# Identity matmuls into free PSUM banks at the stage boundaries of a two-layer decoder

### Which function is being tuned?

```python
x = x + _L0_attn_ref(_layernorm(x, axis=-1), ...)
x = x + _L0_xattn_ref(_layernorm(x, axis=-1), ctx_1024, ctx_1024, ...)
x = x + _L0_ffn_ref(_layernorm(x, axis=-1), ...)
x = x + _L1_attn_ref(_layernorm(x, axis=-1), ...)
x = x + _L1_xattn_ref(_layernorm(x, axis=-1), ctx_1024, ctx_1024, ...)
x = x + _L1_ffn_ref(_layernorm(x, axis=-1), ...)
return x
```

### What was edited?

A helper `keep_going(pe, n, bank)` issues n matmuls of the float32 identity by itself, 128 x 128, into a PSUM bank that nothing else uses at that point; the results are not read. It signals nothing and waits for nothing. It is called at thirteen places, in the loops in some cases.

```diff
--- before.py
+++ after.py
@@ -814,6 +814,11 @@
                                        rows[:, j, k * P:(k + 1) * P], ident[:])
             ins.then_inc(done.sem, 1)
 
+        def keep_going(pe, n, bank):
+
+            for _ in range(n):
+                pe.matmul(ps[:, bank, 0:P], ident[:], ident[:], start=True, stop=True)
+
         def pe_context(pe, layer):
             for m in range(KC):
                 for k in range(KC):
@@ -941,6 +946,8 @@
                     scores(i, U, 1)
                 if layer == 0 and here(i + 2):
                     project_prev(i + 2)
+                if layer == 0 and i == -1:
+                    keep_going(pe, 18, 1)
                 if layer == 0 and here(i + 1):
                     pe_turn_in(pe, layer, i + 1)
                 if layer == 1 and here(i + 1):
@@ -949,11 +956,15 @@
                     turn_probs(U, 0)
                 if layer == 0 and here(i + 1):
                     queries(U + 1)
+                if i == NP:
+                    keep_going(pe, 8, 0)
                 if here(i - 1):
                     pe.wait_ge(x_no.sem, x_no.upto(U - 1))
                     out_rows(oT, xw["o"], OUT, x_wo)
                 if here(i - 2):
                     turn_out(i - 2, U - 2)
+                if i == NP:
+                    keep_going(pe, 10, 0)
                 if layer == 0 and i == NP + 1:
                     pe_bias(pe)
 
@@ -1311,7 +1322,9 @@
                     if r == 2 and not last:
                         turn(e + 1, 1 - s)
 
+            keep_going(pe, 28, 4)
             turn(0, 0, 0, FIRST)
+            keep_going(pe, 4, 4)
             expert(0, 0, first=True)
             expert(1, 1)
             with pe.Fori(1, E // 2 - 1) as i:
@@ -1610,9 +1623,13 @@
                     ins = pe.matmul(ps[:, 6, 0:D], oTR[:, m, :], woR[:, m, :], start=(m == 0), stop=(m == KC - 1))
                 ins.then_inc(e_y.sem, 1)
 
+            keep_going(pe, 20, TURN)
             pe.wait_ge(e_w, 3)
             pe.wait_ge(x_cr.sem, x_cr.upto(1))
+            keep_going(pe, 20, TURN)
             for i in range(-2, NT):
+                if i == 0:
+                    keep_going(pe, 6, TURN)
                 if on(i):
                     scores(i)
                 if on(i + 1):
@@ -1622,6 +1639,8 @@
                 if on(i + 1):
                     if on(i):
                         update(i)
+                    if i == -1:
+                        keep_going(pe, 7, TURN)
                     turn_qk(i + 1)
                 if on(i + 2):
                     turn(i + 2)
@@ -2212,6 +2231,7 @@
 
             for s_ in (a_xt, a_r, a_vs):
                 pe.wait_ge(s_.sem, s_.upto(NP - 1))
+            keep_going(pe, 12, 4)
 
             def scores(n, sl, t):
 
@@ -2301,8 +2321,10 @@
                 pe.wait_ge(h_ld[n].sem, h_ld[n].upto(0))
                 for t in range(TB):
                     scores(n, n, t)
+                    keep_going(pe, 2, 4)
                     if n == 1 and t == 4:
                         turn_max(0, 0)
+            keep_going(pe, 6, 4)
             for n in range(4):
                 head(n, n, 0, n == 0)
             with pe.Fori(1, B * H // 4 - 1) as i:
@@ -2330,6 +2352,7 @@
             pe_count(pe, STEPS + 6)
             pe_before(pe, STEPS + 7)
             pe_ids(pe, STEPS + 8, 1)
+            keep_going(pe, 18, 4)
             pe_experts1(pe)
```

### What did one profiled run look like?

How to read it: one execution, slowest core, us unless ns; L and a number is a source line. 1 busy time by engine, 2 the same in 40 slices (tenths; PEclk the granted TensorE clock), 3 DMA queues, 4 the chain that set the end, 5 groups by cost and what they waited for, 6 DMA issues and landing times. The chain is left out here.

```text
span 1782.9 us, 29275 instructions
## 1 busy us (share of the span) xinstructions
PE 1575.3 (88%) x9415; PEld 1050.6 (59%) x9416; DVE 1020.5 (57%) x2024; ACT 599.9 (34%) x1167; POOL 409.7 (23%) x839
## 2 busy tenths in 40 slices
PE   6899999999969961699999999969998938999996
PEld 5433333333346740577777777736556627999996
DVE  6778888888639967411122111168889964444443
ACT  3267777777735530111111111123336610000000
POOL 1000000000013410324222211136653312333332
PEclk9799999999989975799999999979999968999998
DMA  2112221111320120132233331110006115666664
GB/s 74 40 36 60 56 58 37 43 40 42 112 78 13 37 75 4 45 89 48 74 92 100 100 86 15 13 51 2 1 2 213 37 60 170 180 182 180 193 176 117
DMA packets 89222, 134.90 MB, mean 76 GB/s; under 512 B 17712, under 2 KB 66224, under 8 KB 88976
## 3 DMA queue, kind: packets, MB, share of 16 engines
q1 hardware_dynamic: 73968, 113.08, 20.2%
q0 software_dynamic: 15168, 20.72, 7.3%
HBM read 98.04 MB, written 20.84 MB: 67 GB/s over the span
## 5 line engine op out<-in xcount | busy, mean ns | idle before, releaser
L2111 DVE TENSOR_REDUCE mx<-ps 128x1 f32<-128x1024 f32 x256 | 306.2, 1217 | 58.6 <-PE ps L2220 58.5
L2010 ACT ACTIVATE turns_of_use<-ps 128x512 f32<-128x512 f32 x512 | 281.5, 596 | 132.1 <-PE ps L2227 130.0
L1295 PE MATMUL ps<-xTe,wide 128*128 128x320 f32 x1024 | 279.4, 435 | 1.0 <-issue 1.0
L1295 PEld LDWEIGHTS ps<-xTe,wide 128*128 128x128 f32 x1024 | 195.5, 191 | 82.1 <-issue 2.5
L1362 DVE TENSOR_TENSOR hTe<-prT,ps 128x320 f32<-128x320 f32 x128 | 62.5, 488 | 214.3 <-ACT prT L1334 209.0
L2227 PE MATMUL ps<-QS,KS 99*128 99x512 bf16 x512 | 163.7, 388 | 6.9 <-ACT turns_of_use L2010 4.7
L507 POOL TENSOR_TENSOR nv<-nv 128x2 f32<-128x2 f32 (+2 forms) x84 | 17.7, 211 | 616.4 <-DVE nv L698 612.0
L2220 PE MATMUL ps<-KS,QS 96*128 96x512 bf16 x512 | 145.1, 397 | 9.8 <-DVE mx L2111 6.9
L1452 PEld LDWEIGHTS ps<-xw_all,w1t 128*128 128x128 f32 x1248 | 145.8, 192 | 3.8 <-issue 1.0
L1452 PE MATMUL ps<-xw_all,w1t 128*128 128x128 f32 x1248 | 146.3, 276 | 1.3 <-ACT xw_all L1484 1.3
L1334 ACT ACTIVATE prT<-ps 128x320 f32<-128x320 f32 x128 | 56.0, 437 | 264.4 <-PE ps L1295 255.9
(11 more groups left out here) (313 smaller groups left out, 2139.3 us busy)
## 6 DMA issues: line engine op xcount, KB each, us to landing
w1t<-in_L_ffn_w SPq DMA_DIRECT2D x39, 1024.0 KB
wide<-in_L_ffn_gate_weight SPq DMA_DIRECT2D x8, 1024.0 KB
wide<-_L_ffn_ff_pre_act_weight SPq DMA_DIRECT2D x8, 1024.0 KB
wide<-L_ffn_ff_post_act_weight SPq DMA_DIRECT2D x8, 1024.0 KB
wide<-in_L_ffn_w SPq DMA_DIRECT2D x1, 8192.0 KB, 27.2
QS<-wide SPq DMA_DIRECT2D x192, 32.0 KB, 2.0
KS<-wide SPq DMA_DIRECT2D x192, 32.0 KB, 2.0
VS<-V_all SPq DMA_DIRECT2D x32, 128.0 KB, 2.1
```

The source lines that it names most:

```text
L1295: ins = pe.matmul(ps[:, 3 + 2 * (q % 2) + n, 0:HC], wt[:, k, f * P:f * P + P], xTe[:, k, hf * HC:hf * HC + HC], start=(k == 0), stop=(k == ...
L2010: act.activation(PT[:, q % 8, :], ps[:, 4 + q % 2, :], ACT.Exp).then_inc(h_e.sem, 1)
L2111: v.tensor_reduce(mx[:, s, t:t + 1], ps[:, 2 * (t % 2):2 * (t % 2) + 2, :], AX.XY, ALU.max).then_inc(h_rm.sem, 1)
```

### How fast was the old version?

| what | us |
|---|---|
| median of 3 runs | 1781.63 |
| profiled execution, own time | 1784.68 (span 1782.9) |
| TensorE busy | 1575.3 (88%), mean granted clock 0.942 |
| first heads, 64.87 to 74.29: 8 row maxima of VectorE | 9.42 |
| same stretch: two pieces of score matmuls (L2220 x4) | 2.17 |
| from 84.65: first transposed scores, after the wait for the maxima's DMA | granted clock 0.50 |
| drain of layer 0's context attention: idle before L900 at 638.19 | 2.37 |
| same drain: idle before L848 at 647.59, and before L879 at 652.33 | 2.50 and 0.68 |
| drain in layer 1: idle before L848 at 1437.19, and before L879 at 1440.29 | 2.49 and 0.68 |
| first experts: idle before L1277 at 728.52 (rows gathered by GpSimd) | 7.78 |
| retention: idle before L1537 at 1171.17 (normalised rows from ScalarE) | 9.80 |
| last experts: idle before L1158 at 1479.13, then L1158 x32 | 6.46, 3.38 |

### What was predicted before the run?

TensorE was taken to bound the kernel inside its long stages, each starting after a wait and then at 1.2 GHz. The terms summed to 14 us at best, taken as 11 us: 1770.5 us, range 1762 to 1779 us.

### What happened to the run time?

Faster: a run takes 0.96% less time than it did.

| | before | changed |
|---|---|---|
| five runs each, median us | 1788.03 (1781.4 to 1788.87) | 1769.45 (1768.11 to 1770.81) |
| profiled execution, own time (span) us | 1784.68 (1782.9) | 1768.23 (1766.4) |
| TensorE busy us, mean granted clock | 1575.3, 0.942 | 1601.0, 0.965 |

The ratio of the runs is 0.9904, with an interval of 0.9881 to 0.9928: about 17 us less. The two profiled spans differ by 16.5 us. TensorE has more busy time than before and the kernel is shorter. The runs of the kernel before lie 7.5 us apart, those of the changed one 2.7 us.

The account below looks back on a forecast made before the run.

Parts of the forecast that it names:

- Retention's start: Four matmul pieces on the chain at half the clock, 3.78 us instead of 1.98; 40 fillers fit the 9.80 us wait: 5 us.
- the second twenty fillers: In retention, in the strongest way to a slower kernel: they come after the last wait and cost 4.6 us more.
- First experts: 28 fillers take 6.6 us inside the 7.78 us wait; eight matmuls at 4.61 us need about half; with gates 3.5 us.
- First heads: VectorE's maxima set the pace until 84.65 us; behind it ten microseconds run at half the clock: worth 3 us.
- Start of the first context attention and last experts: Context attention's start gains 1 us; last experts gain 1.5 us, from L1158's 3.38 us and a little more.
- The drains: Ends of both context attentions: 0 gain together; ten fillers before a 0.68 us wait push the logits by 0.5 to 1.7 us.
- the step under it: In layer 0's drain the clock falls in the wait before L900, ahead of any filler, so most stays lost.
- The price of a filler: Each filler costs about 146.3 / 1248 = 0.12 us at the full clock, about 0.23 us at half.
- The cut from 14 to 11 us: Over the whole kernel: sum of 14 us at best, taken as 11 us because the clock may not rise in time everywhere.

### Why was the prediction right?

The main cause of the outcome is the clock at the starts of the stages. With the fillers TensorE's mean granted clock rose from 0.942 to 0.965, and the kernel took 1769.45 us, 0.9904 of the time before. With the same calls moving 2 columns instead of 128 the clock stayed at 0.939 and the kernel took 1802.68 us, slower than before. Nothing in the work itself was removed. The time of 1770.5 us was forecast as 1781.63 us, the median before of three runs, less 11 us, from a sum of 14.

That 1769.45 us lies so near is in part luck. The gain was about 17 us and not 11, and the kernel before, over more runs, took 1788.03 us (five) and 1786.08 us (thirteen others) and not 1781.63. The two errors, of 4 to 6 us each, cancel. The direction and the stages that pay were not luck.

- **Retention's start** was put at 5 us, from four pieces of matmuls at 3.78 us each that take 1.98 us at the full clock. It measured 5.4 us (35.07 to 29.71), and with its fillers alone that start was 5.0 us shorter. Right in size and in cause, not in the count: the pieces took 3.78, 1.73, 3.78 and 3.13 us before and 1.99, 1.03, 1.99 and 1.99 after, and four at 3.78 would have made 7 us. The fear that the second twenty fillers come after the last wait and cost 4.6 us was a misreading. They run ahead of the wait for ScalarE's normalised rows, 9.80 us before and 0.46 us after.
- **First experts** were put at 3.5 us and measured 3.6 us. Eight matmuls went from 4.61 to 2.39 us, and as TensorE had no gap behind them, every microsecond arrived at the end of the stage. Right.
- **First heads** were put at 3 us. In the profile their last output came 3.4 us earlier: 6.4 us gained within the heads, 2.9 us lost ahead of them. With the fillers of the heads alone the kernel took 1781.55 us, ratio 0.9975. Right in the sum; the loss ahead of them had not been counted. The part behind the row maxima, where the forecast had its 3 us, gave 4.3 us (418.0 to 413.7 from the first transposed scores to the last head's output).
- **Start of the first context attention and last experts** were put at 1 and 1.5 us and measured 2.25 and 2.3 us. Both terms were too small: 18 fillers kept the clock full where 3.78 us of query matmuls (1.99 us after) had been at half, and the last experts' first weights ran at full speed too.
- **The drains** were put at 0 for both. The profile has 3.9 us gained in layer 0's and 3.7 us lost in layer 1's context attention. Without the drains' fillers the changed kernel took 1770.04 us against 1769.45. So zero held in the sum, with the other starts filled; with the drains' fillers alone the kernel was about 7.5 us faster, and there it did not. In layer 1 the ten fillers pushed the logits by 1.4 us, inside the 0.5 to 1.7 forecast, but the wait behind them (5.33 us before, 4.01 after) took that up. And the step under it, that in layer 0 the clock falls ahead of any filler so that most of the loss stays, did not hold as a fixed thing. The clock did not fall there in the changed kernel, nor without the drain's fillers. Whether a drain loses it changed from kernel to kernel, on the same wait of 2.3 us.
- **The price of a filler** was the step that missed: 0.12 us at the full clock and 0.23 us at half, from 146.3 us over 1248 records of a 128 x 128 float32 matmul. A float32 matmul leaves two records. Forty calls took 9.09 us, 0.23 us each at the full clock, twice the price. The prediction counted 6.6 us at half the clock for the 28 calls ahead of the first experts; at half, at twice 0.23 us, they would have taken some 12.9 us (an estimate) and overrun the wait of 7.78 us. They took 7.83 us only because the clock rose about 3 us in. With fillers of 2 columns it did not rise, the same 28 calls took 12.09 us, and the experts began 4 us late. The mis-sized price hid how near the longest runs of fillers come to costing time, and it is why the twelve calls ahead of the first scores took 2.9 us.
- **The cut from 14 to 11 us** was for starts where the clock would not rise in time. No filled start had that, and the five stretches that the sum was made of gave 16.9 us by the trace (3.4, 2.25, 3.6, 5.4 and 2.3).

The gains do not add up from single runs of the parts: the heads alone took 0.9975 of the time before, both expert stages and retention 0.9965, the drains 0.9958, and everything but the drains 0.9911. The first two multiply to 0.9940, which leaves 0.3% for the start of the context attention. There the trace has 2.25 us or 0.13% against the kernel before, and 3.4 us against the kernel with only the heads filled (24.38 to 20.94); the intervals, some 0.15% on each ratio, are as wide as what is left. That the drains alone gave about 7.5 us, and nothing beside the others, was not explained: the one execution of that kernel with a trace was its slowest, 1785.09 us at a mean clock of 0.942, against 1778.2 to 1779.4 us at 0.946 to 0.948. Nor is it settled whether a filled retention moves a fall of the clock into layer 1's context attention, which took 115.22 us before and 117.20 to 119.46 us in four kernels with retention filled.

### What carries over to other kernels?

Look in the windows for stretches where the granted clock is 0.5 and TensorE is the engine that the next work waits for. A wait ahead of such a stretch can be filled with matmuls on data that lies ready, written to a free bank; a wait ahead of a chain of small steps of another engine, as the routing here, was left alone, and no run tests it. Size the filler by its own duration at half the clock, or know that it relies on the clock rising under way, and check in the trace how many records a call leaves before dividing a group's time by its count. Where the filler stands behind the last wait, or between pieces that another engine paces, it costs time, more so when the clock is low: the twelve calls ahead of the first scores took 2.9 us, and 28 calls of 2 columns, under which the clock stayed at half, took 12.09 us where 28 of 128 columns, under which it rose, took 7.83.

### What did the runs show of the hardware?

- TensorE busy all the time is not the same as a full clock. With fillers of 2 columns a stretch of 10 us had 10.00 us of matmul and of weight-load busy time at a granted clock of 0.50; fillers of 128 columns in the same wait had it at 1.00 after about 3 us. The Trainium skill, "TensorE: Matmul & The Clock Gate", section "What's actually happening", says that "the default state is throttled, and activity releases the throttle". The trace agrees for the fillers of 128 columns; the fillers of 2 columns did not release it in 12 us, and ahead of retention a full clock fell to 0.50 while they kept TensorE busy for 5.00 of 5.00 us.
- The same code loses or regains the clock at one point in one trace and at another in the next. In four traces with unfilled heads the clock came back between 91.9 and 95.4 us, and layer 0's experts without fillers took from 428.59 to 429.99 us in four traces that have the same code there. The timed runs spread 7.5 us in five of the kernel before and 2.7 us in five of the changed one. In eighteen others of the kernel before the three fastest (1781.42 to 1783.03 us) had a mean clock of 0.943 and the slowest (1789.01 us) 0.939. The Trainium skill, "TensorE: Matmul & The Clock Gate", section "What's actually happening", says that the point of the transition varies by 500 ns either way, depending on where the first matmul lands. The traces agree that it varies; the 3.5 us between the four are more than that.
- A float32 matmul of 128 x 128 took 0.23 us in a row of its kind and left two records. A float32 transpose of that size left one, and four of them took 0.60 to 0.66 us at the full clock.
